# Zero-padded keys from ScalarE's exponentials, other banks for the feed-forward product, and key sums in column tiles, in a linear-attention transformer stage

## The diff under test

Four things are changed together.

1. **kz.** VectorE's four multiplications are gone. ScalarE, which already writes phi_k as the exponential of s2 and s3, writes kz as four more exponentials of the same banks, each with a bias column that is 0 for the rows of one head and -1e30 for the others (strip_bias), so that these come out as zero. The new step kz stands behind h1 in a new list ACT; s2 and s3 become free only after it. A counter phi_k tells TensorE that the transposes of keys may start.
2. **F1** fills s0, s1, n1 and w1 in place of s0 to s3. ScalarE takes relu of the third product alone, VectorE of the other three.
3. **sums** on TensorE: in place of eight products with 128 weight columns there are 32 with 32 (one for each strip of 32 rows), and each streams only the 2 heads that the strip wants: 36 columns, or 18 for the last chunk. All go to w0. It now waits for both copies of k_tok before it starts.
4. **sums** on VectorE: one copy and three additions build the running sums in k_sum, straight from w0 (72, 72, 72 and 36 columns), then two multiplications with own_head (504 columns each, now both inputs in SBUF) write kv. The w0 bank is free after the last addition. The three additions in kv are gone.

```diff
-    DVE = "values Wo Wo_norm mapk keys weights F1 sums S0 F2 nums F2_norm S1".split()
-    WITH = dict(Wo_norm="Wo", F2_norm="F2")
-    FILLS = dict(weights="", turn="w0", project="w1 w0", values="n1", mapq="s0 s1", mapk="s2 s3", keys="w0 w1", sums="w0 w1",
+    ACT = "turn att project mapq A1 mapk h1 kz weights F1 A0".split()
+    DVE = "values Wo Wo_norm keys weights F1 sums S0 F2 nums F2_norm S1".split()
+    WITH = dict(Wo_norm="Wo", F2_norm="F2", kz="mapk")
+    FILLS = dict(weights="", turn="w0", project="w1 w0", values="n1", mapq="s0 s1", mapk="s2 s3", keys="w0 w1", sums="w0",
...
-                 nums="w0 n1", att="n0", Wo="n0", h1="n0", F1="s0 s1 s2 s3", F2="w1")
+                 nums="w0 n1", att="n0", Wo="n0", h1="n0", F1="s0 s1 n1 w1", F2="w1")
...
-                        for t_, bank in enumerate(("w0", "w1")):
+                        for bank in ("w0", "w1"):
                             ready(bank, "keys")
-                            free(bank)
+                        free("w0")
+                        for t_ in range(2):
                             for c in range(TILES):
                                 n = 2 if c < TILES - 1 else 1
-                                t = nc.tensor.matmul(
-                                    ps[bank][:, 2 * c * HALF:(2 * c + n) * HALF].rearrange("p (s n) -> p s n", s=n),
-                                    k_tok[:, t_, c, :],
-                                    v_tok[:, c, 0:n, 8 * t_:8 * t_ + 8, :].rearrange("p s h d -> p s (h d)"),
-                                    start=True, stop=True)
-                            t.then_inc(filled[bank], 1)
+                                at = (t_ * (SPANS - 1) + 2 * c) * PAIR
+                                for r in range(4):
+                                    t = nc.tensor.matmul(
+                                        ps["w0"][strip(r), at:at + n * PAIR].rearrange("p (s n) -> p s n", s=n),
+                                        k_tok[:, t_, c, strip(r)],
+                                        v_tok[:, c, 0:n, 8 * t_ + 2 * r:8 * t_ + 2 * r + 2, :]
+                                        .rearrange("p s h d -> p s (h d)"), start=True, stop=True)
+                        t.then_inc(filled["w0"], 1)
                     elif step == "S0":
-                        wait(pe, "kz", slot, 2)
+                        ready("s2", "mapk")
...
+                    elif step == "kz":
+
+                        for t_, bank in enumerate(("s2", "s3")):
+                            for p in range(2):
+                                t = nc.scalar.activation(kz[t_][:, :, p, :],
+                                                         ps[bank][:].rearrange("p (u n) -> p u n", u=SPANS), ACT.Exp,
+                                                         bias=mem["strip_bias"][:, p:p + 1])
+                            t.then_inc(emptied[bank], 1)
...
+                        full("w0")
+                        new = ps["w0"][:, 0:2 * (SPANS - 1) * PAIR].rearrange("p (t s n) -> p t s n", t=2, n=PAIR)
+                        nc.vector.tensor_copy(k_sum[:, :, 0:2, :], new[:, :, 0:2, :]).then_inc(s["k_sums"], 1)
+                        for c in range(1, TILES):
+                            wait(dve, "k_sums", slot, c)
+                            at = slice(2 * c, min(2 * c + 2, SPANS - 1))
+                            n = at.stop - at.start
+                            t = nc.vector.tensor_tensor(k_sum[:, :, at, :], new[:, :, at, :],
+                                                        k_sum[:, :, 2 * c - 1:2 * c, :].broadcast_to([P, 2, n, PAIR]),
+                                                        ALU.add)
+                            t.then_inc(s["k_sums"] if c < TILES - 1 else emptied["w0"], 1)
+                        wait_emptied(dve, "w0", slot, "sums")
+                        for t_ in range(2):
                             nc.vector.tensor_tensor(
-                                kv[:, :, 8 * t_:8 * t_ + 8, 0:V],
-                                ps[bank][:, 0:(SPANS - 1) * HALF].rearrange("p (c h n) -> p c h n", c=SPANS - 1, h=8),
...
```

More of the change, by code:

```diff
@@ L990, in attend @@
                         wait(pe, "v_pad", slot, 1)
-                        wait(pe, "kv_sum", slot, 3)
+                        wait(pe, "kv", slot, 2)
                     wait_free(pe, bank, slot, f"A{t}")
@@ L1050, in body @@
                         for t_, bank in enumerate(("w0", "w1")):
-                            ready(f"s{2 + t_}", "mapk")
+                            wait(pe, "phi_k", slot, t_ + 1)
                             free(bank)
@@ L1077, in body @@
                     elif step == "S1":
-                        wait(pe, "kz", slot, 4)
+                        ready("s3", "mapk")
                         scores(slot, 1, slot.parity_in)
@@ L1117, in body @@
                         ready("n0", "h1")
-                        for f in range(FT):
-                            free(f"s{f}")
-                            nc.tensor.matmul(ps[f"s{f}"][:], w_1[:, chunk(f)], h1T[:], start=True,
-                                             stop=True).then_inc(filled[f"s{f}"], 1)
+                        for f, bank in enumerate(plan.FILLS["F1"].split()):
+                            free(bank)
+                            nc.tensor.matmul(ps[bank][:], w_1[:, chunk(f)], h1T[:], start=True,
+                                             stop=True).then_inc(filled[bank], 1)
                     elif step == "F2":
-                        for f in range(FT):
-                            ready(f"s{f}", "F1")
+                        for bank in plan.FILLS["F1"].split():
+                            ready(bank, "F1")
                         free("w1")
@@ L1304, in body @@
-                        wait_emptied(dve, "w0", slot, "sums")
-                        wait_emptied(dve, "w1", slot, "sums")
-                        for c in range(1, TILES):
-                            if c > 1:
-                                wait(dve, "kv_sum", slot, c - 1)
-                            sums = kv[:, 2 * c:min(2 * c + 2, SPANS - 1), :, 0:V]
-                            n = sums.shape[1]
-                            nc.vector.tensor_tensor(sums, sums, kv[:, 2 * c - 1:2 * c, :, 0:V]
-                                                    .broadcast_to([P, n, H, V]), ALU.add).then_inc(s["kv_sum"], 1)
+                        full("w0")
@@ L1697, in build @@
         names = ["ident", "router", "moe_gate", "moe_up", "moe_down"]
-        for n in ("upto", "half_norm", "own_head", "strip_head"):
+        for n in ("upto", "half_norm", "own_head", "strip_bias"):
             keep(n, list(ins[n].shape), ins[n].dtype)
@@ L1805, in tables @@
         "own_head": (heads[:P, None] == np.arange(8 * 9)[None, :] // 9).astype(f32),
-        "strip_head": np.stack([(np.arange(P) // 16 % 2 == p) for p in range(2)], axis=1).astype(f32),
+        "strip_bias": np.stack([np.where(np.arange(P) // 16 % 2 == p, f32(0.0), f32(-1e30)) for p in range(2)], axis=1),
         "twos_own": 2.0 * (i // HD == np.arange(2)[None, :]).astype(f32), "ones": np.ones((P, SEQ), f32),
```

53 lines of the change are left out of this document (24 added, 29 removed).

## The computation

```
q, k, v = out @ Wq + bq, out @ Wk + bk, out @ Wv + bv      # 16 heads of 8
phi(x)  = concat(exp(u - n), exp(-u - n)),  u = x' @ omega, n = |x'|^2 / 2, x' = x * 8**-0.25
# causal linear attention, 16 features a head
num = tril(phi(q) phi(k)^T) v + phi(q) (sum over earlier chunks of phi(k)^T v)
den = the same with ones in place of v
h1  = layer_norm(out + (num / den) @ Wo + bo)
out = layer_norm(h1 + relu(h1 @ W1 + bf1) @ W2 + bf2)      # 128 -> 512 -> 128
```

## The kernel as it stood

| what | value |
|---|---|
| median of three runs | 3790.42 us |
| profiled execution, its time | 3792.82 us |
| profiled execution, its span | 3791.1 us |
| mean granted TensorE clock, whole span | 0.974 |
| busy, share of the span: TensorE | 92% |
| VectorE | 71% |
| ScalarE | 44% |
| GpSimd | 24% |

### One profiled run, no edit

The page is one execution under the profiler, slowest core; times in us unless marked ns, Lnnn a source line. Parts: engine busy times, 40 slices in busy tenths (PEclk is TensorE's granted clock), DMA queues, the critical chain, the costliest instruction groups (busy, mean ns, idle before and its releaser), DMA issues. The chain is left out here.

```text
span 3791.1 us, 98421 instructions
## 1 busy us (share of the span) xinstructions
PE 3495.8 (92%) x39640; PEld 2727.7 (72%) x39640; DVE 2686.2 (71%) x6838; ACT 1684.5 (44%) x3438; POOL 902.1 (24%) x781
## 2 busy tenths in 40 slices
PE   4999999999999999799948999999999999977998
PEld 3777777777777777688836777777777777756887
DVE  3666666666666666588866888878888888857787
ACT  2555555555555555433324444444444444423332
POOL 3222233222232322100002322332232223320000
PEclk9999999999999999899979999999999999988999
DMA  2000000000000000000000000000000000000000
GB/s 87 28 25 30 23 28 28 23 28 24 29 25 28 23 24 25 8 1 1 0 15 16 2 16 3 2 16 2 16 2 3 16 2 3 2 2 1 1 1 23
DMA packets 38361, 59.71 MB, mean 16 GB/s; under 512 B 6960, under 2 KB 16688, under 8 KB 37552
## 3 DMA queue, kind: packets, MB, share of 16 engines
q1 hardware_dynamic: 37936, 53.78, 4.2%
HBM read 18.10 MB, written 2.10 MB: 5 GB/s over the span
## 5 line engine op out<-in xcount | busy, mean ns | idle before, releaser
L661 ACT ACTIVATE a_prob<-a_s,a_shift,a_scale 128x128 f32<-128x128 f32 (+3 forms) x512 | 312.1, 614 | 531.1 <-DVE a_shift L744 531.1
L1541 ACT ACTIVATE ffn_silu<-ffn_ps_g 128x512 f32<-128x512 f32 x272 | 161.3, 599 | 383.5 <-PE ffn_ps_g L1491 371.6
L1484 PEld LDWEIGHTS ffn_ps_y<-moe_down,ffn_hidden 128*128 128x128 f32 x2176 | 282.1, 191 | 41.3 <-issue 19.9
L1484 PE MATMUL ffn_ps_y<-moe_down,ffn_hidden 128*128 128x128 f32 x2176 | 288.1, 275 | 17.4 <-DVE ffn_acc L1645 17.4
L943 POOL TENSOR_TENSOR t_rstd<-t_var_eps,minus_half 128x4 f32<-128x4 f32 x96 | 97.7, 1018 | 821.7 <-DVE t_var_eps L1255 821.7
L1193 ACT COPY t_num<-t_n 128x512 f32<-128x512 f32 x96 | 56.3, 586 | 517.9 <-PE t_n L1004 517.4
L1645 DVE SCALAR_TENSOR_TENSOR ffn_acc<-ffn_ps_y,ffn_combine,ffn_acc 128x128 f32<-128x128 f32 x960 | 269.4, 343 | 7.6 <-PE ffn_ps_y L1484 0.5
L1657 DVE TENSOR_TENSOR ffn_hidden<-ffn_silu,ffn_ps_u 128x512 f32<-128x512 f32 x272 | 185.1, 682 | 108.6 <-ACT ffn_silu L1541 74.6
L1330 DVE TENSOR_TENSOR t_mixed<-t_s,upto 128x512 f32<-128x512 f32 x384 | 238.1, 682 | 17.0 <-PE t_s L980 15.2
L408 POOL TENSOR_TENSOR a_k_sin<-a_k_swap,sin_swap 128x512 f32<-128x512 f32 x64 | 81.5, 1274 | 661.6 <-DMA a_k_swap<-a_k_own 661.6
L741 DVE TENSOR_REDUCE a_neg_max<-a_s 128x2 f32<-128x256 f32 (+3 forms) x256 | 208.8, 816 | 32.0 <-PE a_s L560 30.1
(11 more groups left out here) (209 smaller groups left out, 8777.3 us busy)
## 6 DMA issues: line engine op xcount, KB each, us to landing
a_k_swap<-a_k_own SPq DMA_DIRECT2D x128, 128.0 KB, 2.1
a_y_swap<-a_y_own SPq DMA_DIRECT2D x128, 128.0 KB, 2.0
a_staged<-in_pairs SPq DMA_DIRECT2D x8, 384.0 KB, 2.9
t_next<-in_t_w SPq DMA_DIRECT2D x12, 256.0 KB, 2.9
t_next_rows<-in_t_rows SPq DMA_DIRECT2D x6, 448.0 KB, 3.9
x<-in_x SPq DMA_DIRECT2D x8, 256.0 KB, 4.9
out<-x SPq DMA_DIRECT2D x1, 2048.0 KB, 8.7
t_next_sq<-in_t_sq SPq DMA_DIRECT2D x6, 256.0 KB, 2.5
```

Source lines behind the costliest of these rows:

```text
L661: nc.scalar.activation(prob[c % 2][h][:, 0:(c + 1) * P], ps[f"s{h}"][:, 0:(c + 1) * P], ACT.Exp, bias=shift[:, k:k + 1], scale=scale[slot. ...
L1484: t = nc.tensor.matmul(ps_y[e % 2][:, c * P:(c + 1) * P], hidden[e % 3][:, c * P:(c + 1) * P], w_down[:, e * P:(e + 1) * P], start=True, s ...
```

## On the chip

Run time went down by 1.2%.

The changed kernel takes 3742.93 us (median of four runs, 3741.49 to 3746.07), against 3789.68 us for the kernel before in the same comparison: ratio 0.9879, 95% interval 0.9866 to 0.9891. The prediction was 3740, range 3720 to 3769. The profiled execution took 3743.64 us, its span is 3741.9, 49.2 less than the span before. All ratios here compare fast executions alone; of all runs that leaves out one execution, 8031.30 us of e2_kz_only, which stays unexplained.

What follows compares the result with a forecast made beforehand. TensorE, busy nearly without a hole, was taken to set the slot. 46 full slots x 1.09 = 50.1 us, plus 2.3 at the start, minus 1.5 for pauses, gave 50.9 us and a forecast of 3740, range 3720 to 3769.

Steps and rivals of the forecast that it cites:

- The gain of a slot, 1.09 us: TensorE's sums step in each full slot: 1.96 us falls to 0.87, gain between 0.79 and 1.39.
- Leaving the tiles: End of TensorE's sums: going from strips back to the full array costs 0.14 us, taken from A0's length.
- Entering the tiles: Start of TensorE's sums: changing from F1's full array to strips costs 0.07 us, half of at worst 0.14.
- The floor of about 25 ns a product: TensorE's sums: skill rule cited against the step; gain only 0.15 us a slot, time 3783; the trace disagrees.
- kz at nothing: Full slots: VectorE loses 3.12 us, ScalarE gains four exponentials of 2.76 us together; counted as no gain.
- F1's banks at nothing: F1 in full slots: filling other banks and one more VectorE relu of 0.75 us cost nothing.
- VectorE's room at A0: VectorE's mixed[0] ends at 2598.85, A0 wants to start at 2599.10: 0.25 us to spare.
- VectorE late: Rival: VectorE's chain late at A0, TensorE gives back 0.6 us a slot, time 3768; chance 0.17.
- The start: The two slots LEAD and FIRST: work starts 1.3 and about 1.0 us earlier, together 2.3 us gained.
- The pauses: TensorE's instruction-fetch breaks: as many in S1 as before, 1.5 us in all more at S0.
- The rival in which they eat the gain: Rival: sums with S0 and A0 with S1 broken in nearly every slot, 7 us slower, 3798; chance 0.07.
- likeliest case: The whole kernel: the summed forecast holds, with its own range of 3726 to 3753 us; chance 0.61.

Runs made afterwards that it cites:

- e2_kz_only: The kernel before with only kz moved to ScalarE, F1's banks and sums as before; the full slot stayed at 28.36 us, no median given in the text.
- e4: The changed kernel with S0's waits placed ahead of the sums products instead of behind them; 3767 us (3751.54 to 3779.82).
- e10: The changed kernel with VectorE's two kv products made twice in each slot; 3800.50 us.
- e11: The kernel before with 112 one-element memsets ahead of VectorE's transformer code; 3787.66 us, ratio 0.9991.

## Review

### Why the prediction was right, and where it was off

The time came out within 3 us of the forecast, and the mechanism is the one named: TensorE sets the slot, the sums step is shorter, VectorE is in time. Part of the closeness is luck, as the terms show.

- **The gain of a slot, 1.09 us, was mis-sized: it is 0.93**, and 46 x 0.93 = 43 in place of 50. The products: 0.57 us from first to last record, where I took 0.66 between streaming (0.43) and A0's pace (0.89). A group of four records with 36 columns mostly takes 0.032, as streaming has it, but the groups with 18 columns take 0.03 too and not 0.015, and the first ones of each half 0.04 to 0.05. Leaving the tiles: 0.14 was right for what I meant, e4 has 0.11 when nothing else stands there; but I did not count S0's own semaphore instructions, 0.25 us, which the old sums' long products had hidden. Entering the tiles: 0.10 for 0.07; e4, with more semaphore instructions ahead of the sums, has the same 0.10, so these are not what it is. So 0.57 + 0.37 + 0.10 = 1.04 in place of 0.87.
- **The floor of about 25 ns a product** for 1 to 64 columns, which the Trainium skill has ("TensorE: Matmul & The Clock Gate", "Back-to-back issue gap"), would have 64 records take 1.6 us, as an estimate. They take 0.57, 9 ns each: in four column strips it doesn't hold, and the trace decides.
- **kz at nothing**: right, shown by e2 alone. Its four exponentials take 2.41 us together, less than the 2.76 reckoned, and S0 comes 2.3 us behind their end.
- **F1's banks at nothing**: right against the kernel before, but not because they do nothing. The sum took for granted that S0 waits for no relu, and it is the banks that see to it: 0.17 us a slot with the new sums.
- **VectorE's room at A0**: 0.25 predicted, 0.52 measured by e10. The four small operations took 1.0 us and the two multiplications 1.2, against 1.1 and 1.4 reckoned; A0 moved 0.93 and not 1.09; and against it 0.25 us from VectorE's end to A0's start, which the prediction left out. The rival "VectorE late" fell, and with it the upper end of the range.
- **The start**: 1.7 for 2.3 us; builds of the same program scatter by 3 us there.
- **The pauses**: -1.5 predicted, -4.8 by the two profiles, and the builds of the same programs agree (41.4 on the mean before, 46.3 after). The move by 31 records a slot came as predicted: breaks at 34, 38, 42, 45, 49, 53 in slots 5, 9, 13, 17, 21, 25, 3 or 4 further every four slots (4 x 31 = 124 back, and places 128 apart). But they became longer in S1, where I had put them at S0. And the sum had no term for the clock: by the two profiles it is low for 40 us before and 31 after, which took up to some 5 us (half of the difference) off the cost of the longer breaks. The rival in which they eat the gain did not come true here; e4 shows how near it was, 0.25 us less between sums and S0 and half the gain is gone. The Trainium skill ("Runtime: NRT & Kernel Launch", "Instruction fetch mechanics") has blocks of 256 instructions and calls the cost of crossing from one to the next mostly hidden. The size agrees with TensorE's packets here, and the 15.8 us were not hidden.
- **What no step had**: 5.8 us in the second mixture, because VectorE's code ahead of that loop became 144 instructions shorter. e11 shows it without the change. It was neither in the sum nor among the rivals, and it makes up for most of the 7 us that the slots fell short.

Without that accident the kernel would be at some 3749, still in the likeliest case's range; the forecast's centre owes its 3 us to it.

### What to carry to other kernels

Price a shortened step with what stood under it: semaphore instructions of the next step (0.1 us each) and the bank waits that its length hid. When a step gets denser, look at the instruction packets in the DMA queues as well as at the engine: closing a gap of 0.25 us between two dense steps cost more than it gave, and putting one long product in it was the best version of all (3721.80 us), though two gave less and why is open. Count a break at more than its idle time, since the granted clock can fall behind it. And read the stages that weren't touched: an edit that changes the number of instructions ahead of a loop can move a pause into it or out of it.

### What the runs showed of the hardware that was not expected

- 64 matmul records with 32-column weights and 36 or 18 columns streamed go through in 0.57 us: a group of four strips takes 0.032 us with 36 columns, as streaming alone would, and 0.03 with 18, where streaming would be 0.015. A0's 0.055 a group agrees with its 64 columns.
- Breaks in TensorE's stream move exactly with its instructions (64 instructions, 32 records), and end 1.2 to 1.8 us behind the landing of a 16384-byte instruction packet (all 22 in the changed kernel, all 40 in e4). They vary in length; with the clock they make 12 us over 45 slots between executions of one program.
- Behind a break the granted clock can fall to its lower level: F2 then took 5.47 us in place of 3.84.
- A loop's back edge costs VectorE 2.3 to 2.6 us or nothing, depending on the place of its code: 5.8 us over three passes, switched by 112 memsets in another stage, with a packet of instructions landing in each pause.
- 112 and 144 empty instructions on VectorE and 64 on TensorE, none with a wait, are in no trace and moved nothing; 112 memsets and 16 tiny products moved what they should.
